# Moving one load and the last sequence's stores out of the projection stages and into the attention core stages

## The diff under test

SyncE no longer issues the load of sequence 1's stacks and the 12 stores of the last sequence in the projection stages. Both core stages begin with them: a wait until sequences 0 and 1 are stored, and the load of sequence 1. The second core then issues all 12 stores; the causal one issues 3 in each of its first 4 groups, ahead of the next group's shift rows. In the projection stages the waits that went with the load, in sequence 2, go as well. The store itself becomes a method of `Stacks`, unchanged in what it writes.

```diff
--- before.py
+++ after.py
@@ -370,13 +370,6 @@
         st.kept_sems += stored
         n_loads = len(w_parts) + QK + 1
 
-        ROWS_OF = (slice(0, 3), slice(3, 5), slice(5, 6))
-
-        def stack_rows(b, m, rows):
-
-            x = qk_scratch[b, m // DC].rearrange("(r m d) h t -> m r (d h) t", m=DC, d=HD // DC)
-            return x[m % DC, rows].rearrange("r p t -> p r t")
-
         def by_dim(w, c, at):
 
             return w[:, c, at:at + D].rearrange("p (h d) -> p d h", d=HD)
@@ -406,19 +399,15 @@
                     for kk in stacks.k:
                         sp.dma_start(kk[STACK:], shift_ones[:].unsqueeze(1).to_broadcast([Stacks.SHIFT, HEADS, SEQ])
                                      ).then_inc(ones_in, 16)
-                for b in range(SEQS):
+                for b in range(SEQS - 1):
                     for m in range(QK):
 
                         sp.wait_ge(qk_lo, count(QK * b + m + 1))
-                        for x, rows in enumerate(ROWS_OF):
-                            n = rows.stop - rows.start
-                            parts = (qk_parts[:, m, x].unsqueeze(1).to_broadcast([P, n, SEQ]) if m < DC
-                                     else qk_parts[:, m, 0:n])
-                            sp.dma_start(stack_rows(b, m, rows), parts).then_inc(stored[m], 16)
-                        if 1 <= b <= 2:
+                        stacks.store(sp, b, m)
+                        if b == 1:
 
                             sp.wait_ge(stored[m], count(16 * STORES * b))
-                    if 1 <= b <= 2:
+                    if b == 1:
                         stacks.load(sp, b - 1)
                 if stacks.shifted:
                     for n in range(len(stacks.k)):
@@ -575,6 +564,7 @@
 
     LOADS = 2
     SHIFT = 2
+    ROWS_OF = (slice(0, 3), slice(3, 5), slice(5, 6))
 
     def __init__(self, nc, ctx, name, qk_scratch, shifted):
         self.shifted = shifted
@@ -586,6 +576,13 @@
         self.arrived = [ctx.enter_context(nc.semaphore(f"{name}_stack_in{s}")) for s in range(2)]
         self.quad_arrived = [ctx.enter_context(nc.semaphore(f"{name}_quad_in{g}")) for g in range(4)]
         self.scratch = qk_scratch
+
+    def store(self, sp, b, m):
+        by_row = self.scratch[b, m // DC].rearrange("(r m d) h t -> m r (d h) t", m=DC, d=HD // DC)[m % DC]
+        for x, rows in enumerate(self.ROWS_OF):
+            n = rows.stop - rows.start
+            parts = (self.parts[:, m, x].unsqueeze(1).to_broadcast([P, n, SEQ]) if m < DC else self.parts[:, m, 0:n])
+            sp.dma_start(by_row[rows].rearrange("r p t -> p r t"), parts).then_inc(self.stored[m], 16)
 
     def load(self, sp, b):
         for x, stack in enumerate((self.q, self.k)):
@@ -655,9 +652,13 @@
                         row = q[b % 2][STACK + r:STACK + r + 1, 4 * g:4 * g + 4].rearrange("r j (i t) -> r (j i) t", t=P)
                         sp.dma_start(row, shift[:, group % 2, r]).then_inc(shift_in[group % 2], 16)
 
+                stacks.wait_stored(sp, 1)
+                stacks.load(sp, 1)
                 shift_rows(0)
                 for group in range(GROUPS):
                     b, g = place(TPS * group)
+                    if b == 0:
+                        stacks.store(sp, SEQS - 1, g)
                     if group + 1 < GROUPS:
                         shift_rows(group + 1)
                     if b + 2 < SEQS:
@@ -858,6 +859,10 @@
         with nc.Block() as block:
             @block.sync
             def _(sp):
+                stacks.wait_stored(sp, 1)
+                stacks.load(sp, 1)
+                for m in range(2 * D // P):
+                    stacks.store(sp, SEQS - 1, m)
                 for b in range(2, SEQS):
 
                     stacks.wait_stored(sp, b)
```

## The computation

```python
h = _L0_tok_ref(x, L0_tok_weight)                       # quantised embedding rows
h = h + _L0_attn_ref(_layernorm(h, axis=-1), ...)       # causal attention, then a layer norm
h = h + _L0_ffn_ref(_layernorm(h, axis=-1), ...)        # 8 experts, top 2
h = h + _L1_attn_ref(_layernorm(h, axis=-1), ...)       # attention with a relative position bias
h = h + _L1_ffn_ref(_layernorm(h, axis=-1), ...)        # three layers with +1/-1 weights

# attention 0
q = split_heads(x @ Wq + bq); k = split_heads(x @ Wk + bk); v = split_heads(x @ Wv + bv)
att = jnp.einsum('bhtd,bhsd->bhts', q, k) * (1.0 / math.sqrt(Dh))
att = jax.nn.softmax(jnp.where(causal[None, None], att, -jnp.inf), axis=-1)
o = jnp.einsum('bhts,bhsd->bhtd', att, v)
# attention 1
scores = jnp.einsum('bhqd,bhkd->bhqk', q, k) * scale + rel_pos_bias[rel][None, None]
out = jnp.einsum('bhqk,bhkd->bhqd', jax.nn.softmax(scores, axis=-1), v)
```

## Where the time went without the edit

| | |
|---|---|
| time, median of 3 runs | 1454.49 us (1454.44 to 1457.18) |
| profiled execution: its own time | 1460.34 us |
| profiled execution: span from the first to the last instruction | 1458.6 us |
| mean granted TensorE clock | 0.898 |
| TensorE busy | 1082.2 us, 74% |
| VectorE busy | 757.6 us, 52% |
| ScalarE busy | 636.4 us, 44% |
| GpSimd busy | 223.3 us, 15% |
| moved by DMA | 128.15 MB, mean 88 GB/s |

### Profiler output for the unedited kernel

The page is one execution under the profiler, slowest core; times in us unless marked ns, Lnnn a source line. Parts: engine busy times, 40 slices in busy tenths (PEclk is TensorE's granted clock), DMA queues, the critical chain, the costliest instruction groups (busy, mean ns, idle before and its releaser), DMA issues. The chain is left out here.

```text
span 1458.6 us, 23986 instructions
## 1 busy us (share of the span) xinstructions
PE 1082.2 (74%) x7606; PEld 715.6 (49%) x7607; DVE 757.6 (52%) x1972; ACT 636.4 (44%) x1219; POOL 223.3 (15%) x331
## 2 busy tenths in 40 slices
PE   0005739989565099999999618289999996589998
PEld 0005603333255067676676417267777774545554
DVE  2457547777185622222222167388888886453432
ACT  2443515665301023333323125389999995132221
POOL 4002002333342022222222111000000001410000
PEclk9999859999765599999999958689999998789999
DMA  9942962210393100101101045910321002000000
GB/s 352 429 188 80 271 196 67 67 45 2 112 367 59 36 29 29 36 29 36 33 32 33 17 141 187 281 52 19 72 52 38 2 2 58 5 1 15 14 14 15
DMA packets 71416, 128.15 MB, mean 88 GB/s; under 512 B 18461, under 2 KB 58981, under 8 KB 68005
## 3 DMA queue, kind: packets, MB, share of 16 engines
q1 hardware_dynamic: 66820, 114.76, 24.5%
q0 software_dynamic: 4512, 12.33, 2.7%
HBM read 92.40 MB, written 34.47 MB: 87 GB/s over the span
## 5 line engine op out<-in xcount | busy, mean ns | idle before, releaser
L974 DVE CUSTOM_DVE_ANT_0 attn_core_neg<-attn_core_ps_s,neg_rel 128x512 f32<-128x512 f32 x256 | 169.4, 688 | 45.8 <-PE attn_core_ps_s L876 45.7
L932 ACT ACTIVATE attn_core_prob<-attn_core_neg,attn_core_row_min 128x512 f32<-128x512 f32 x256 | 176.4, 719 | 34.0 <-DVE attn_core_row_min L974 33.7
L885 PE MATMUL attn_core_ps_t<-ident,attn_core_prob 128*128 128x128 f32 x1024 | 162.4, 282 | 12.0 <-ACT attn_core_prob L932 11.9
L885 PEld LDWEIGHTS attn_core_ps_t<-ident,attn_core_prob 128*128 128x128 f32 x1024 | 118.1, 142 | 58.4 <-ACT attn_core_prob L932 47.6
L1560 ACT ACTIVATE experts_h_t<-experts_ps_t,b1c 128x128 f32<-128x128 f32 x312 | 84.7, 383 | 136.2 <-PE experts_ps_t L1511 136.2
L1499 PE MATMUL experts_ps_h<-w_all,experts_x_t 128*128 x312 | 142.9, 601 | 1.2 <-ACT experts_x_t L1551 0.6
L1518 PE MATMUL experts_ps_y<-w_all,experts_h_t 128*128 x624 | 141.2, 379 | 2.1 <-ACT experts_h_t L1560 2.1
L797 DVE CUSTOM_DVE_ANT_0 attn_core_junk<-attn_core_ps_s,neg_causal 128x256 bf16<-128x256 f32 (+3 forms) x256 | 115.7, 489 | 42.7 <-PE attn_core_ps_s L689 39.2
L1518 PEld LDWEIGHTS experts_ps_y<-w_all,experts_h_t 128*128 128x128 f32 x624 | 115.6, 190 | 16.9 <-issue 2.8
L1585 DVE COPY experts_h<-experts_ps_h 128x512 f32<-128x512 f32 x78 | 54.0, 692 | 130.3 <-PE experts_ps_h L1499 130.3
L876 PE MATMUL attn_core_ps_s<-attn_k,attn_q 96*128 96x512 bf16 x256 | 98.8, 387 | 28.2 <-PEq L82 27.8
(11 more groups left out here) (255 smaller groups left out, 1805.9 us busy)
## 6 DMA issues: line engine op xcount, KB each, us to landing
embed_ring<-in_L_tok_weight SPq DMA_DIRECT2D x16, 2000.0 KB, 14.7
w_all<-in_L_ffn_w SPq DMA_DIRECT2D x16, 1024.0 KB, 12.7
qk_scratch<-attn_qk_parts SPq DMA_DIRECT2D x32, 384.0 KB, 4.6
attn_q<-qk_scratch SPq DMA_DIRECT2D x6, 1536.0 KB, 10.2
attn_k<-qk_scratch SPq DMA_DIRECT2D x6, 1536.0 KB, 15.8
qk_scratch<-attn_qk_parts SPq DMA_DIRECT2D x32, 256.0 KB, 4.7
qk_scratch<-attn_qk_parts SPq DMA_DIRECT2D x32, 128.0 KB, 4.7
combine_y<-y_rows SPq DMA_DIRECT2D x4, 1024.0 KB, 7.9
```

The costliest lines, as they stand in the source:

```text
L885: last = nc.tensor.transpose(ps_t[slot][:, kt * P:(kt + 1) * P], prob[:, slot, kt * P:(kt + 1) * P], ident[:])
L932: nc.scalar.activation(prob[:, slot, 0:width[i]], neg[:, slot, 0:width[i]], ACT.Exp, bias=row_min[:, slot:slot + 1], scale=-1.0).then_inc( ...
L974: nc.vector.tensor_tensor_reduce(neg[:, slot, 0:width[i]], ps_s[n % 2][:, 0:width[i]], neg_bias[:, lo:lo + width[i]], 1.0, BIG, ALU.add, A ...
```

## A guess before measuring

SyncE's queue was taken to bound the kernel between projection stage and core. Gains of 12.5 and 12.2 us, 24.7 us together, less 1 us for the causal core's stores, gave 1430.8 us, range 1426 to 1438 us.

## Measured

The edit saved 1.6% of the run time.

| | before | after |
|---|---|---|
| time, median | 1455.15 us (4 runs, 1454.44 to 1457.18) | 1432.57 us (4 runs, 1430.08 to 1433.13) |
| ratio | | 0.9839, 95% interval 0.9822 to 0.9856 |
| profiled execution: its own time | 1460.34 us | 1432.14 us |
| profiled execution: span | 1458.6 us | 1430.4 us |
| mean granted TensorE clock | 0.898 | 0.909 |

The kernel became 22.6 us faster (1455.15 less 1432.57); the interval allows 21.0 to 25.9 us. The same bytes move and the same work is done.

What follows compares the result with a forecast made beforehand.

Steps and rivals of the forecast that it cites:

- The bound at the handover: Both handovers: SyncE's queue ends the projection stage; moved, 12.5 and 12.2 us of idle time go, 2.5 us stay.
- The load as the reason why the stores are slow: End of projection stage: sequence 1's 3 MB load lies ahead of 12 stores, DMA engines full at 293 GB/s.
- The load is over before the first shift rows: Causal core's start: sequence 1's load takes 10.8 us, over before shift rows that came 12.7 us after its start.
- Stores between the load of 4 heads and the next shift rows: Causal core, four early groups: 1.6 MB take 5.4 of 6.1 us, so mostly fit; 1 us allowed in all.
- The slower side: Causal core: shift rows wait behind stores and load, stalling TensorE some 7 us in four groups each; 1458 us; slower 0.02.

## Afterwards

### Why the prediction was right, and which step was wrong

The main cause is the barrier at the end of the projection stages, which waited for SyncE to issue the last sequence's 12 stores. Behind the 3 MB load of sequence 1 that took until 12.5 us after VectorE's last split in the first attention. The change takes the stores out of the stage: VectorE's idle time there fell from 15.03 to 2.27 us in the first attention and from 14.71 to 2.40 us in the second, 25.1 us together. The timed gain is 22.6 us, and its interval, 21.0 to 25.9 us, holds that sum. The forecast was a gain of 24.7 us less 1 us, a time of 1430.8 us; 1432.57 us was measured, inside its range of 1426 to 1438 us.

- **The bound at the handover: right.** The prediction held that SyncE's queue, not compute, ends the stage, and that 2.5 us of the idle time stay. 2.27 and 2.40 us stayed. With only the stores moved, and the load still issued in the projection stage, the idle times were again 2.27 and 2.40 us, and the kernel took 1429.55 us; so the stores' place is enough for the whole gain at the barriers, and the load of sequence 1 did not have to move.
- **The load as the reason why the stores are slow: right.** With only the load moved, SyncE issued the 12 stores in 8.49 us in place of 17.49 us; the idle times were 6.12 and 6.22 us, and the kernel took 1438.45 us. The two parts overlap: alone, the load gives 8.9 us and the stores 12.8 us at the first barrier, together 12.8 us. In the Trainium skill, the page "DMA: Bandwidth & Descriptors", section "Issuing engines are not separate DMA queues", calls a sequencer's time to start a transfer usually small beside the transfer itself. Here it wasn't: in the kernel before, of the 12 stores behind the load SyncE issued 4 in 2.52 us, and then spent 7.90 us on the fifth. Full DMA engines alone don't do that: with only the load moved they were as full (0.98 to 1.02 of their time) while the 12 stores went out in 8.49 us. What made the difference is the load's 3 MB ahead in the queue.
- **"The load is over before the first shift rows": wrong.** The prediction priced the load's 3 MB at 293 GB/s, 10.8 us. That rate was a mean over loads and stores. In the profile after, the load alone ran at 237 GB/s, which makes 13.3 us, and landed 15.4 us after its issue. The shift rows issued 12.6 us into the core stood behind it, and TensorE waited 0.8 us for them; with only the stores moved, so that the load had run before the core, it did not wait. The term was put at nothing. It came to about 0.3 us on the groups that follow, too little to move the forecast, which had 1 us for the stores.
- **Stores between the load of 4 heads and the next shift rows: right that they fit.** After group 0 the groups kept their rhythm; TensorE waited for no shift rows after the first ones. The three stores of a group, issued 1.8 to 3.6 us long, were not held up as 12 in a row are. So the allowance of 1 us for the four groups was not used up by them. The second core, which the prediction said had nothing in the queue that hurries, took 279.8 us from VectorE's first instruction to the next stage's first load, and 280.0 us before.
- **The slower side: a real mechanism that this placing avoids.** It needed shift rows to queue behind bulk transfers. With all 12 stores issued ahead of the first shift rows TensorE waited 9.03 us for them, mostly because they were issued 6.65 us later, and the kernel took 1438.1 us; with the load put behind the first shift rows it waited 6.48 us for the second ones, and one execution took 1439.69 us. The section "Queues, rings and completion order" of the same page of the Trainium skill says that each DMA engine takes up a ring's descriptors in order; both runs agree with it (in the second one the rows that were awaited landed 9.5 us after their issue). They also show that the load's place ahead of the first shift rows is better than the one behind them: the core's first 12.6 us need nothing from the queue.

Between the profiled executions the difference is 28.2 us, more than the timed 22.6 us; the profiled execution before was 5.2 us slower than the median of its kernel. Of the 3.1 us beyond the two handovers 1.0 us lie in the causal core, and there in its last stretch, where nothing was changed: the granted clock was 0.92 before (22 us long, TensorE busy for 15.6 us) and 0.99 after (21 us long, busy for 14.3 us). That clock does not follow the moved transfers: it was 1.00 with only the load moved, 0.92 with only the stores moved, 0.96 with all 12 stores at the core's start and 0.92 with the load behind the first shift rows. The rest is spread over the other stages. Why the medians show 22.6 us where the barriers gave 25.1 us is left open; runs of one kernel lie 3 to 6 us apart.

### What to carry to other kernels

A queue's issue time belongs to the stage that issues, and a barrier waits for it even if nobody waits for the data. Look for transfers at the end of a stage that the next stage doesn't read at once, and issue them in the next one, beginning with the last in the queue: here moving the 12 stores gave the whole gain at the barriers, and the load ahead of them only made them slower to issue. Then issue them a few at a time, each with enough time until the next small, urgent transfer. For the price take the rate of that kind of transfer alone, not a mean over kinds, and check every later urgent transfer, not only the first.

### What I had not expected of the hardware

- Loads from this scratch and stores to it run at different rates, both with full DMA engines: the load alone at 237 GB/s in the kernel after. With all 12 stores issued behind the load at the core's start it was 232 GB/s in the stretch of the load and 337 GB/s in the 9 us after it, in which mainly the stores ran. The columns are stretch, length, busy time of PE, PEld, DVE, ACT and POOL, granted clock, DMA share, GB/s:

```profile
191.00:204.00 13.00, 10.11 (x25) 2.53 (x25) 10.86 (x49) 0.27 (x1) 0.00 (x0) 0.50 0.98 232
204.00:213.00 9.00, 2.30 (x4) 0.41 (x4) 3.13 (x12) 0.00 (x0) 0.00 (x0) 0.50 1.01 337
```

- With the load issued behind the first shift rows, a wait of 6.5 us in the middle of a dense stretch came with a causal core that was 10.4 us longer: the granted clock fell from 0.98 to 0.50, that is to 1.2 GHz, and was still there in the 8 us in which TensorE worked again without a break.
- With the same code, the stretch between the second output stage's first load and the first store of the result took 97.5 us in the kernel after and 94.3 us with only the stores moved. Over 10 us in it the granted clock was 0.67 and 0.90, and TensorE did 41 and 59 matmuls in the same 7.83 us of busy time; that the clock is the whole cause is not shown.
- SyncE can issue some transfers behind a 3 MB load quickly and is then held up by a single one: 4 stores in 2.52 us and the fifth in 7.90 us in the kernel before, 4 in 2.25 us and the fifth in 7.74 us with all 12 stores issued behind the load at the core's start.
